# A two-layer attention and mixture-of-experts kernel: the routers move into the attention stages, with setup and weight loads placed earlier

## What was changed

`route` was a stage of its own. It becomes a class whose parts run in front of each engine's program in the attention's block. Each engine then waits that the norm's remaining loads have landed (`router.later`), which a block end had ensured before; GpSimd's scatter waits for `routed`. The router's temporaries lie in a tile of the attention that isn't used yet, and its matmuls write PSUM bank 7. The arithmetic of the router is the same.

```diff
+class Route:
...
+    def on_act(self, act):
+        act.wait_ge(self.shifted, 1)
+        nc.scalar.activation(p, q, ACT.Exp).then_inc(self.exped, 1)
...
+    def on_pe(self, pe):
+        pe.wait_ge(self.hot_ready, 1)
...
+        nc.tensor.matmul(self.ps[:, 7, 0:NT * E], self.tri[:], rhs, start=True, stop=True)
+        nc.tensor.matmul(self.ps[:, 7, NT * E:2 * NT * E], self.ones[:], rhs, start=True, stop=True).then_inc(self.counted, 1)
...
+    def on_dve(self, dve):
...
+        dve.sem_inc(self.routed, 1)
```

In the banded attention (the same lines stand in the full attention, where `router.scratch` is `probT`), with a swap of two VectorE stages:

```diff
+    router.scratch = masked[:].rearrange("p a h k -> p (a h k)")
+    router.lay()
     start()
...
         def _(sp):
+            sp.wait_ge(*router.later)
...
         def _(pool):
+            pool.wait_ge(*router.later)
...
+                        pool.wait_ge(router.routed, 1)
                         scatter.step(pool, b * G + u // 8)
...
         def _(pe):
+            router.on_pe(pe)
+            pe.wait_ge(*router.later)
...
         def _(dve):
+            router.on_dve(dve)
+            dve.wait_ge(*router.later)
...
-                    for stage, m in ((normalise, s - 3), (invert, s - 2), (mask_scores, s), (add_out, s - 4), (keep_turned, s - 1)):
+                    for stage, m in ((invert, s - 2), (normalise, s - 3), (mask_scores, s), (add_out, s - 4), (keep_turned, s - 1)):
...
         def _(act):
+            nc.scalar.preload_act_table(ACT.Exp)
+            router.on_act(act)
+            act.wait_ge(*router.later)
```

The full attention's setup on GpSimd moves into the second norm, and `spread` is loaded with the norm's first loads:

```diff
+            if prepare:
+                spread, xnb, spread_hi, spread_lo, vaug, placed = prepare
+                pool.wait_ge(first_loaded, 16 * len(first))
...
+                            nc.gpsimd.tensor_scalar(to, cols, float(on), None, ALU.mult)
...
+                nc.gpsimd.memset(vaug[:, :, :, HD1:], 0.0).then_inc(v_zeroed, 1)
+                nc.gpsimd.memset(placed[:], 0.0).then_inc(v_zeroed, 1)
+                pool.wait_ge(v_zeroed, 2)
+                nc.gpsimd.memset(vaug[:, :, :, HD1:HD1 + 1], 1.0).then_inc(v_zeroed, 1)
+                pool.wait_ge(xnT_ready, S // CH)
+                nc.gpsimd.tensor_copy(xnb[:], xnT[:, 0:S])
```

The second experts' two large weights (2 MB each) go into `xnT` and `xn_all`, once the last batch's tokens are copied and the last rows are scattered; `bup1` and `bdown1` (16 KB and 4 KB) are still loaded in the experts' block:

```diff
+        @block.sync
+        def _(sp):
+            sp.wait_ge(*router.later)
+            sp.wait_ge(xnb_ready, ONE + B - 1)
+            sp.wait_ge(scatter.sent, B * scatter.each)
+            for dst, src in ahead:
+                sp.dma_start(dst, src).then_inc(ahead_loaded, 16)
...
+        t["up1"], t["down1"] = xnT[:].rearrange("p (e f) -> p e f", f=F), xn_all[:]
+        ahead = pairs(["up1", "down1"])
...
-                t["ident"], sb, ps, sem, alone, pairs(["up1", "bup1", "down1", "bdown1"]))
+                t["ident"], sb, ps, sem, alone, pairs(["bup1", "bdown1"]), (ahead_loaded[1], len(ahead)))
```

More of the change, by code:

```diff
@@ L20 @@
 CAP = int(1.25 * T / E)
+SH = P // GH
 LAG = 3
@@ L133, in _ @@
                 nc.gpsimd.memset(zeros[:, D:D + 1].bitcast(U32), NOWHERE).then_inc(zero_ready, 1)
+            if prepare:
+                spread, xnb, spread_hi, spread_lo, vaug, placed = prepare
+                pool.wait_ge(first_loaded, 16 * len(first))
+                for kind in range(2):
+                    for copy in range(3):
+                        cols = spread[:, kind].rearrange("p g (i r) -> p g i r", r=SH)[:, :, :, copy * HD1:(copy + 1) * HD1]
+                        low = (copy == 1) if kind == 0 else (copy == 2)
+                        for dst, on in ((spread_hi, not low), (spread_lo, low)):
+                            to = dst[:, kind].rearrange("p g (i r) -> p g i r", r=SH)[:, :, :, copy * HD1:(copy + 1) * HD1]
+                            nc.gpsimd.tensor_scalar(to, cols, float(on), None, ALU.mult)
+                    for dst in (spread_hi, spread_lo):
+                        to = dst[:, kind].rearrange("p g (i r) -> p g i r", r=SH)[:, :, :, 3 * HD1:]
+                        cols = spread[:, kind].rearrange("p g (i r) -> p g i r", r=SH)[:, :, :, 3 * HD1:]
+                        nc.gpsimd.tensor_scalar(to, cols, 0.0, None, ALU.mult)
+                nc.gpsimd.memset(vaug[:, :, :, HD1:], 0.0).then_inc(v_zeroed, 1)
[4 more added lines that the diff above has]
+                nc.gpsimd.tensor_copy(xnb[:], xnT[:, 0:S])
             for g in range(G if split else 0):
@@ L228, in layer_norm, with banded_attention @@
     return rest_loaded, 16 * (len(rest) + len(zero) + (2 * G if split else 0))
-def banded_attention(nc, x, xnT, qkv_parts, ahead, ahead_loaded, wo, biases, cos, sin, mask, ident, scatter, sb, ps, sem, alone):
+def banded_attention(nc, router, x, xnT, qkv_parts, ahead, ahead_loaded, wo, biases, cos, sin, mask, ident, scatter, sb, ps, sem, alone):
     sem, start = count_from_one(nc, sem)
@@ L606, in _ @@
             run(act, program)
[L609 to L701, removed]
-                do(nc.vector.tensor_tensor(a[:], a[:], ends[:, None, :].to_broadcast(full), ALU.add))
-                for k in range(2):
-                    do(nc.vector.tensor_tensor(b[:], a[:], hot[k][:], ALU.mult))
-                    do(nc.vector.tensor_reduce(place[:], b[:], AX.X, ALU.add))
-                    do(nc.vector.tensor_copy(plan["scatter"][:, k, :], place[:]))
-            else:
-                do(nc.vector.tensor_copy(plan["expert"][:], tiles[:]))
-                do(nc.vector.tensor_tensor(b[:], a[:], hot[0][:], ALU.mult))
-                do(nc.vector.tensor_reduce(place[:], b[:], AX.X, ALU.add))
-                do(nc.vector.tensor_scalar(small[:], place[:], float(CAP), None, ALU.is_lt))
-                do(nc.vector.tensor_tensor(weight[0], weight[0], small[:], ALU.mult))
-                do(nc.vector.tensor_scalar(least[:], least[:], float(E), float(CAP), ALU.add, ALU.mult))
-                do(nc.vector.tensor_tensor(place[:], place[:], least[:], ALU.add))
-                do(nc.vector.tensor_scalar(small[:], small[:], -float(2 * T), float(2 * T), ALU.mult, ALU.add))
-                do(nc.vector.tensor_tensor(place[:], place[:], small[:], ALU.add))
-                do(nc.vector.tensor_copy(plan["scatter"][:, 0, :], place[:]))
-        @block.scalar
-        def _(act):
-            nc.scalar.preload_act_table(ACT.Exp)
-            act.wait_ge(shifted, 1)
-            nc.scalar.activation(p[:], q[:], ACT.Exp).then_inc(exped, 1)
-        @block.tensor
-        def _(pe):
-            pe.wait_ge(hot_ready, 1)
-            rhs = q[:].rearrange("p t e -> p (t e)")
-            nc.tensor.matmul(ps[:, 0, 0:NT * E], tri[:], rhs, start=True, stop=True)
-            nc.tensor.matmul(ps[:, 1, 0:NT * E], ones[:], rhs, start=True, stop=True).then_inc(counted, 1)
-        @block.sync
-        def _(sp):
-            loaded, loads = later
-            sp.wait_ge(loaded, loads)
@@ new lines, with __init__, lay, piece @@
+class Route:
+    def __init__(self, nc, name, logits, top, plan, iota, tiles, tri, ones, later, scratch, ps, sem, slots=None):
+        self.nc, self.logits, self.top, self.plan, self.iota, self.tiles = nc, logits, top, plan, iota, tiles
+        self.tri, self.ones, self.later, self.scratch, self.ps, self.slots = tri, ones, later, scratch, ps, slots
+        self.step, self.shifted, self.exped, self.counted = sem(name + "step"), sem(name + "shifted"), sem(name + "exped"), sem(name + "counted")
+        self.hot_ready, self.routed = sem(name + "hot_ready"), sem(name + "routed")
+    def lay(self):
+        used = 0
+        def piece(*shape):
+            nonlocal used
+            n = math.prod(shape)
+            flat = self.scratch[:, used:used + n]
+            used += n
+            return flat.rearrange("p (a b) -> p a b", b=shape[1]) if len(shape) == 2 else flat
+        self.p, self.q, self.eq = piece(NT, E), piece(NT, E), piece(NT, E)
+        self.hot = [piece(NT, E) for k in range(self.top)]
+        self.small, self.least, self.place = piece(NT), piece(NT), piece(NT)
+        self.count, self.start, self.ends = piece(E), piece(2, E), piece(E)
+        self.count_i = piece(E).bitcast(I32)
+        self.past = piece(self.plan["n"], E)
+        self.owner = self.q.rearrange("p t e -> p (t e)")[:, 0:self.plan["n"]]
+        return self
+    def on_act(self, act):
+        nc, p, q = self.nc, self.p, self.q
+        act.wait_ge(self.shifted, 1)
+        nc.scalar.activation(p, q, ACT.Exp).then_inc(self.exped, 1)
+    def on_pe(self, pe):
+        nc = self.nc
+        pe.wait_ge(self.hot_ready, 1)
+        rhs = self.q.rearrange("p t e -> p (t e)")
+        nc.tensor.matmul(self.ps[:, 7, 0:NT * E], self.tri[:], rhs, start=True, stop=True)
+        nc.tensor.matmul(self.ps[:, 7, NT * E:2 * NT * E], self.ones[:], rhs, start=True, stop=True).then_inc(self.counted, 1)
+    def on_dve(self, dve):
+        nc, logits, top, plan, iota, tiles, ps, slots = self.nc, self.logits, self.top, self.plan, self.iota, self.tiles, self.ps, self.slots
+        p, q, eq, hot, small, least, place = self.p, self.q, self.eq, self.hot, self.small, self.least, self.place
```

(129 more changed lines are left out.)

36 lines of the change are left out of this document (18 added, 18 removed).

## The program it belongs to

```python
x = L0_attn_hidden_states                      # (4, 1024, 128)
xn = _layernorm(x, axis=-1)
x = x + _L0_attn_ref(xn, ...) + _L0_ffn_ref(xn, ...)
xn = _layernorm(x, axis=-1)
x = x + _L1_attn_ref(xn, ...) + _L1_ffn_ref(xn, ...)
# _L0_attn_ref: 16 heads of 64, rope, band of 128 back, softmax, output projection
# _L0_ffn_ref: softmax(flat @ Wr), top 2 of 8, renormalised; sum of w * ((silu(x@Wg) * (x@Wu)) @ Wd)
# _L1_attn_ref: 16 heads of 8, rope, full softmax, output projection
# _L1_ffn_ref: softmax(tokens @ wg), top 1, at most 640 tokens an expert; w * (relu(x@w1 + b1) @ w2 + b2)
```

## The kernel as it stood

| | |
|---|---|
| median of 3 runs | 2273.85 us (2272.22 to 2273.88) |
| profiled execution | 2273.95 us, span 2272.2 us |
| TensorE matmuls | 1981.4 us, 87% of the span |
| VectorE | 1480.7 us, 65% |
| ScalarE | 1266.8 us, 56% |
| GpSimd | 668.9 us, 29% |
| mean granted TensorE clock | 0.931 of full speed |

### One profiled run, no edit

The page is one execution under the profiler, slowest core; times in us unless marked ns, Lnnn a source line. Parts: engine busy times, 40 slices in busy tenths (PEclk is TensorE's granted clock), DMA queues, the critical chain, the costliest instruction groups (busy, mean ns, idle before and its releaser), DMA issues. The chain is left out here.

```text
span 2272.2 us, 47120 instructions
## 1 busy us (share of the span) xinstructions
PE 1981.4 (87%) x14064; PEld 1264.8 (56%) x14065; DVE 1480.7 (65%) x3375; ACT 1266.8 (56%) x3071; POOL 668.9 (29%) x661
## 2 busy tenths in 40 slices
PE   4399999999999989999436999999999999997794
PEld 4288788788888876666322433433343334332573
DVE  5577767777767763333547887877877787871343
ACT  1166666665666654444101676766777677776342
POOL 2254435444454422333125113122212311300232
PEclk6699999999999999999656899999999999999897
DMA  9110011101011301111520000000000000000213
GB/s 278 47 57 31 30 31 48 38 30 31 30 48 38 140 12 34 40 41 40 149 53 10 1 1 1 1 12 1 1 1 12 1 1 1 11 1 17 90 39 93
DMA packets 73125, 87.54 MB, mean 39 GB/s; under 512 B 8847, under 2 KB 60952, under 8 KB 72146
## 3 DMA queue, kind: packets, MB, share of 16 engines
q1 hardware_dynamic: 65938, 72.05, 10.9%
q0 software_dynamic: 6976, 12.84, 1.7%
HBM read 54.61 MB, written 31.68 MB: 38 GB/s over the span
## 5 line engine op out<-in xcount | busy, mean ns | idle before, releaser
L1422 ACT ACTIVATE a_probT<-ps 128x512 f32<-128x512 f32 x1024 | 544.9, 600 | 257.2 <-PE ps L1256 256.2
L1316 DVE TENSOR_REDUCE a_halfmax<-ps 128x2 f32<-128x1024 f32 x512 | 601.4, 1220 | 119.8 <-PE ps L1203 116.2
L1256 PE MATMUL ps<-a_qm,a_padded 64*128 64x512 f32 x1024 | 363.2, 446 | 9.2 <-ACT a_probT L1422 6.8
L1256 PEld LDWEIGHTS ps<-a_qm,a_padded 64*128 64x128 f32 x1024 | 161.5, 187 | 304.8 <-ACT a_probT L1422 271.3
L561 ACT ACTIVATE a_prob<-a_masked,a_negmax 128x256 f32<-128x256 f32 (+1 forms) x512 | 249.4, 489 | 141.2 <-DVE a_negmax L495 139.2
L1203 PE MATMUL ps<-a_padded,a_qs 64*128 64x512 f32 x1024 | 285.7, 477 | 46.0 <-DVE a_halfmax L1316 23.8
L1266 PE MATMUL ps<-a_probT,a_vaug 128*32 128x512 f32 x2048 | 275.4, 610 | 0.7 <-ACT a_probT L1422 0.7
L338 POOL TENSOR_TENSOR a_qk<-a_rope 128x512 f32<-128x512 f32 x128 | 163.0, 1286 | 293.3 <-DVE a_rope L478 285.2
L1143 POOL TENSOR_SCALAR a_padded<-a_ks,strip 128x512 fp32r<-128x512 f32 x64 | 99.4, 1565 | 495.4 <-ACT a_ks L1377 495.4
L382 PE MATMUL ps<-a_xn_hi,a_w_qk 128*128 128x512 f32 x512 | 199.5, 432 | 31.3 <-DMA a_w_qk<-qkv_parts 20.6
L844 POOL DMA_INDIRECT rows_out<-e_y,e_tag x120 | 116.8, 973 | 285.1 <-DMA rows_out<-e_y,e_tag 153.3
(11 more groups left out here) (196 smaller groups left out, 3508.2 us busy)
## 6 DMA issues: line engine op xcount, KB each, us to landing
a_w_qk<-qkv_parts SPq DMA_DIRECT2D x16, 1024.0 KB, 5.3
e_xt<-rows_in SPq DMA_DIRECT2D x120, 65.0 KB, 1.8
rows_in<-n_zeros SPq DMA_DIRECT2D x1, 4940.0 KB, 36.7
a_w_v<-qkv_parts SPq DMA_DIRECT2D x16, 256.0 KB, 3.1
up<-in_up SPq DMA_DIRECT2D x2, 2048.0 KB, 14.3
n_got<-rows_out SPq DMA_DIRECT2D x16, 256.0 KB, 5.4
rows_in<-n_zeros SPq DMA_DIRECT2D x1, 2860.0 KB, 21.0
n_w_raw<-in_qkv SPq DMA_DIRECT2D x1, 2560.0 KB, 9.2
```

The source lines that it names most:

```text
L1256: nc.tensor.matmul(line_bank(n), padded[rows, k % G, HEADS[i] % 2, kt * P:(kt + 1) * P], qm[rows, k % 2, qc * CH:(qc + 1) * CH], start=Tru ...
L1316: nc.vector.tensor_reduce(halfmax[:, k % 2, t, pair::2, c], banks, AX.X, ALU.max, negate=True).then_inc(dve_free, 1)
L1422: nc.scalar.activation(probT[:, u % NPB, :], line_bank(n), ACT.Exp, scale=HD1 ** -0.5).then_inc(line_free, 1)
```

## Timing with the edit

Run time went down by 1.5%.

The changed kernel took 2240.07 us, the median of 4 runs (2236.76 to 2243.68), against 2273.22 us before (4 runs, 2272.22 to 2273.88): a ratio of 0.9852, 95% interval 0.9837 to 0.9868, or 33.2 us less.

What follows compares the result with a forecast made beforehand. Where the change acts, short serial stretches between stages bound the kernel, while TensorE is nearly always at work inside the attentions. Gains 8.5 + 14.7 + 12.1 + 3 = 38.3 us give 2235.5 us, range 2226 to 2245.

Steps and rivals of the forecast that it cites:

- First attention: Between router end and first rotation (11.1 us): all but 2.2 us of openings runs beside the router; gain 8.5 us.
- The discount: First attention's gain cut from 8.9 to 8.5 us: TensorE fills only two bank pairs ahead, then restarts at low clock.
- Full attention: Second router's end to first rotation: GpSimd's setup moves behind the norm's VectorE work, 16.7 us less 2 charged; net 14.7.
- Second experts: Before TensorE's first work there: large weights load behind the last batch, 15.6 us shrink to 3.5; net 12.1 us.
- The swap: First attention: reciprocal ahead of the normalising multiply attacks TensorE's 11.0 us wait for a_rinv; gain 3 us.
- The way to a slower kernel: First attention: swap delays the normalising multiply in 128 head-group blocks, 0.35 us each, 45 us; about 2283 us; slower 0.02.

## Afterwards

### Why the prediction was right, with four terms off

The forecast was 2235.5 us, 2226 to 2245, faster at 0.96. The kernel took 2240.07 us against 2273.22 before: in the range and 4.6 us above the point. Of the forecast 38.3 us, 33.2 came.

**The main cause** is that the attention's first work no longer stands in a row behind the router, and that the second experts' weights are there when they are needed. With both routers put back into blocks of their own and nothing else undone, the kernel took 2251.3 us, 11.2 us more; with the weights' loads put back alone 2251.1 us, 11.1 us more; with the routers and the full attention's setup put back together 2263.3 us, 23.2 us more. The last number and the 11.1 us of the weights add up to 34.3 us, where 33.2 were measured (36.3 when each kernel is set against the kernel before in the runs beside it, so these sums hold to some 3 us). The engines' busy times did not move (TensorE 1981.4 us before, 1981.0 after).

**First attention: 8.5 us forecast, 7.0 measured at its first rotation.** The account was that all between the router's end and the first rotation (11.1 us) would run beside the router, less 2.2 us of block openings that stay in a row: 8.9 us, and 8.5 after a discount of 0.4. All of it did run beside the router: VectorE's idle time there fell from 11.14 to 0.27 us. What was missed is that the router's chain gets longer: 25.6 us against 24.1. GpSimd now splits the tokens beside it, and a VectorE instruction of 0.43 us took 1.43. When GpSimd was made to wait for the router's end, the chain took 24.1 us again, though the first rotation then came 3.2 us later, counted from the norm's copy of the logits. The 8.9 us of the sum less this 1.5 are 7.4, and the norm in front of it ended 0.4 us later in that execution. The discount was for TensorE, which can project only a little ahead and then starts again at its low clock. The trace has this: after 9.6 us without work the granted clock was 0.5 again (1.2 of 2.4 GHz) from 86.37 to about 89.5, with 0.63 us for a projection matmul that takes 0.39 at full clock. But it lies behind the first rotation, and the attention from there on took 752.8 us against 753.3, so it cost nothing that shows.

**Full attention: 14.7 us forecast, 13.5 measured.** The sum was 16.7 us won behind the second norm, less 2 us that the norm itself would lose. The 2 us were too few: the norm lost 3.8 us, and 4.6 to 5.1 in the three other profiled kernels with the same norm and GpSimd beside it. Two causes, told apart by their place in the trace: `spread`, loaded ahead of the tokens, put the norm's first addition off from 4.8 to 6.8 us behind its first load, and GpSimd's memsets held VectorE, 1.66 us (3.04 us in those three other kernels) for an instruction that takes 0.17. With GpSimd kept off, only the second cost went. The 17.3 us won behind the norm are 0.6 more than the 16.7 forecast.

**The reason given for that term was wrong, though its size was near.** Between the second router's end and the first rotation 18.9 us passed before the change. The forecast credited most of them to moving GpSimd's setup into the norm. With the full attention's setup put back alone the kernel took 2239.98 us, no more than with it moved: the router's chain, 15 us on VectorE, hides 13 us of setup on GpSimd just as the norm does, and a cost is paid in either place. In the router it was 4.3 us, from GpSimd beside VectorE. In the norm it was 3.6 us, of which 1.7 came from GpSimd beside VectorE and 1.9 from the early load of `spread`. Only with the routers outside does the setup's place count: 12.0 us by the medians, of which the stretch between the norm and the attention shows 8.1. Two moves that hide the same stretch share one gain.

**Second experts: 12.1 us forecast, 11.5 measured.** The two large weights were to be there already. The estimate of what is left, small tables and first rows, was 3.5 us from the first issue to TensorE's first matmul; it measured 4.5.

**The swap: 3 us forecast; this step failed.** In the first attention VectorE was to make the reciprocals (`a_rinv`) ahead of the normalising multiply (`a_ctxT`), and this was to take a part of TensorE's 11.0 us wait for `a_rinv`. The wait became one of 11.2 us for `a_ctxT`, and with the swap undone it was 11.0 us for `a_rinv` and the kernel took 2241.2 us, within the scatter of the changed kernel's 2240.1; a gain of 1 or 2 us is neither shown nor excluded. In the kernel the matmul waits for both results of VectorE, and VectorE makes them one after the other: the swap changes which of them comes last, and by the length of the wait not when the last one comes. One wait of VectorE, for `a_scale`, became 14 us shorter, but its busy time stayed (545.2 us before, 543.6 after) and so did the attention's length: the idle time only moved.

**The way to a slower kernel** (the swap holding back the normalising multiply in each of the 128 blocks) did not come: the first attention took 752.8 us against 753.3. The reciprocal that now comes first takes 0.17 us.

The four terms missed by 1.5, 1.2, 0.6 and 3 us, 6.3 in all; some 1 us came back between them, inside the attentions and at the end, where executions of one kernel differ by as much (the changed kernel's runs lie 6.9 us apart).

### What to carry to other kernels

A chain of small instructions on one engine, with a block end behind it, is a place to look first: let the other engines' next work start beside it, and keep the idle engines' results (here a projection in PSUM) waiting for its end. When two moves hide work behind different things, ask what each is worth once the other is made; here the setup's move was worth nothing once the router ran beside the attention's first work. An engine that "stands free" is not free of charge if it shares a way into memory with the one on the path: a place where the other waits anyhow may be better for its long instructions (not tried here; holding GpSimd back for the whole chains cost 14 us). And before two stages are swapped to feed a waiting engine, check whether it needs both.

### What the runs showed of the hardware

- A VectorE instruction of a few elements can be held for a whole GpSimd instruction, or two in a row: a copy of 8 elements a partition took 3.51 us beside memsets of 2.66 and 0.95 us, and a tensor_scalar of 4 elements 3.04 us beside the same two (in three kernels), where each takes 0.17 us alone. Small instructions in a chain are hit as hard as large ones, since the length is GpSimd's.
- Not every pair was held. Beside GpSimd's 16 short tensor_scalars, VectorE's statistics kept their lengths (0.87 us for four, in the norm with the setup beside it and without). In the first router three VectorE instructions fell beside GpSimd's two subtractions: the two with two SBUF inputs took 1.43 and 0.91 us instead of 0.43 and 0.42, and the tensor_reduce between them its usual 0.42.
- The loads of 2 MB each during the full attention, issued 0.4 us apart, landed in 8.0 and 13.6 us, and the attention took no longer: 902.9 us with them, 903.7 with the loads put off.
